# Expert routing groups of 7, 3, 4 and 2 tiles in a fused two-layer kernel

## What was changed

The groups are 7, 3, 4 and 2 tiles instead of 7, 4, 3 and 2. The slots of the first group are computed in batch 11 and its tile 0 is sent there; the second group (tiles 7 to 9) is routed in batches 13 and 14 instead of 14 and 15. Tiles 1 to 6 follow two a batch in batches 12 to 14, and tile 7 is sent in batch 15 around a root. GpSimd's roots stand before the second send of a batch, and the matmuls `positions` and VectorE's steps of the last batch are placed accordingly.

```diff
@@ -49,7 +49,7 @@
 PIECES = [(0, 2, 0, P, 0, 0), (2, 3, 0, DH, 0, 2 * P), (2, 3, DH, P, 1, 0), (3, TILES, 0, P, 1, DH)]
 SENDS = [(0, 0, P, 0), (2, DH, P, 1), (1, 0, P, 0), (3, 0, P, 1), (2, 0, DH, 0), (4, 0, P, 1)]
 LATER_TILES = [(4, 10), (10, NB)]
-GROUPS = [(0, 7), (7, 11), (11, 14), (14, NB)]
+GROUPS = [(0, 7), (7, 10), (10, 14), (14, NB)]
 QB = 32
 QUADS = NB // 4
 UNITS = P // QB
@@ -647,12 +647,12 @@
                                    mask[layer][:, bass.ds(b, 1), 0:k].broadcast_to([P, 4, k]),
                                    ALU.add).then_inc(s["bias_ready"], 1)
 
-            def scatter(t, g):
+            def scatter(t, g, choices=range(TOPK)):
                 if t == GROUPS[0][0]:
                     pool.wait_ge(scratch_out, SCRATCH_ALL)
                 if t == GROUPS[g][0]:
                     pool.wait_ge(s["r_pay"], 2 * (g + 1))
-                for c in range(TOPK):
+                for c in choices:
                     held(pool, s[f"slots_out{c}"], 16 * t)
                     pool.indirect_dma_start(slot_d[c], bass.IndirectOffsetOnAxis(dest_u[:, t, c:c + 1], 0),
                                             Y[:, t, :], None).then_inc(s[f"slots_out{c}"], 16)
@@ -693,34 +693,40 @@
             def attention_second():
                 def batch(b, i):
                     late = isinstance(b, int) and b >= NB - 4
-                    t = 2 * (b - NB + 4)
+                    t = 2 * (b - NB + 4) + 1
                     if not no(b, NB - 1):
                         pool.wait_ge(s["probs_ready"], 4 * (b + NB) + 1)
                         for u in range(UNITS - 1):
                             mask_bias(1, b + 1, u, 1 - i)
-                    if late:
+                    if no(b, NB - 1):
+                        scatter(t, 1, (0,))
+                    elif late:
                         scatter(t, 0)
                     if not no(b, NB - 1):
                         values_set(1, b + 1, 1 - i)
                         pool.wait_ge(s["probs_ready"], 4 * (b + NB) + 3)
                         mask_bias(1, b + 1, UNITS - 1, 1 - i)
+                    if not (no(b, 0) or no(b, 1)):
+                        output_rstd(b - 2, i)
+                    if no(b, NB - 1):
+                        scatter(t, 1, (1,))
+                    if no(b, NB - 5):
+                        scatter(0, 0)
                     if late and not no(b, NB - 1):
                         scatter(t + 1, 0)
-                    if not (no(b, 0) or no(b, 1)):
-                        output_rstd(b - 2, i)
                     if no(b, 0):
                         f_scale(QUADS - 1)
                     if no(b, 2):
                         f_input_rstd(QUADS - 1)
 
                 over(pool, NB, batch, 4, 6)
-                for t in range(GROUPS[1][0], GROUPS[1][1] - 1):
+                for t in range(GROUPS[1][0] + 1, GROUPS[1][1]):
                     scatter(t, 1)
+                scatter(GROUPS[2][0], 2)
                 output_rstd(NB - 2, 0)
-                scatter(GROUPS[1][1] - 1, 1)
-                scatter(GROUPS[2][0], 2)
+                scatter(GROUPS[2][0] + 1, 2)
                 output_rstd(NB - 1, 1)
-                for t in range(GROUPS[2][0] + 1, GROUPS[2][1]):
+                for t in range(GROUPS[2][0] + 2, GROUPS[2][1]):
                     scatter(t, 2)
 
             attention_first()
@@ -1065,6 +1071,9 @@
                         if u == 2 and no(b, NB - 5):
                             pe.wait_ge(s["q_ready"], 2 * (b + NB + 2))
                             positions(0, 1)
+                        if u == 2 and no(b, NB - 2):
+                            pe.wait_ge(s["q_ready"], 4 * NB)
+                            positions(1, 0)
                         if u == 2 and not first:
                             values(B - 1, 1 - i)
                         if u == 2 and not first and not no(b, NB - 2):
@@ -1081,8 +1090,6 @@
                     project(1, NB - 3, 1, False)
                     scores(1, NB - 1, 1, 1)
                     turn_probs(B - 1, 3, 0)
-                    pe.wait_ge(s["q_ready"], 4 * NB)
-                    positions(1, 0)
                     scores(1, NB - 1, 2, 1)
                     values(B - 1, 0)
                     scores(1, NB - 1, 3, 1)
@@ -1090,10 +1097,10 @@
                     project(1, NB - 2, 0, False)
                     turn_probs(B, 2, 1)
                     values_pair(B, 1)
+                    positions(2, 1)
                     turn_probs(B, 3, 1)
                     project_heads_out(1, NB - 2, 0, 4, 8)
                     values(B, 1)
-                    positions(2, 1)
                     project(1, NB - 1, 1, False)
 
                 over(pe, NB, batch, 2, 6)
@@ -1411,7 +1418,7 @@
                             input_T(1, b + 2, i)
                         if u == 1 and no(b, NB - 6):
                             route_exp(0)
-                        if u == 1 and no(b, NB - 2):
+                        if u == 1 and no(b, NB - 3):
                             route_exp(1)
 
                 def last_batch(B, n):
@@ -1424,8 +1431,8 @@
                     weights(n + 2, 2)
                     outputs(B - 1, 1, 0)
                     pair_T(B, 1)
+                    route_exp(2)
                     weights(n + 3, 3)
-                    route_exp(2)
                     weights_T(B, 2, 1)
                     outputs(B, 0, 1)
                     weights_T(B, 3, 1)
@@ -1914,10 +1921,17 @@
                             route_share(0)
                         if u == 2 and no(b, NB - 5):
                             route_positions(0, 1)
-                        if u == 1 and no(b, NB - 4):
+                        if u == 3 and no(b, NB - 5):
                             route_slots(0)
+                        if u == 0 and no(b, NB - 3):
+                            route_logits(1)
+                        if u == 3 and no(b, NB - 3):
+                            route_top(1)
                         if u == 0 and no(b, NB - 2):
-                            route_logits(1)
+                            route_share(1)
+                        if u == 3 and no(b, NB - 2):
+                            route_positions(1, 0)
+                            route_slots(1)
 
                 def out_moments(b, i):
                     moments(b + NB, i)
@@ -1926,28 +1940,24 @@
                 def last_batch(B, n):
                     biased(n, 0, 1)
                     divide(B - 1, 3)
-                    route_top(1)
-                    route_share(1)
+                    finish(NB - 4, 0)
                     out_stats(1, NB - 3, 1)
+                    out_moments(NB - 3, 1)
                     biased(n + 1, 1, 1)
-                    out_moments(NB - 3, 1)
-                    route_positions(1, 0)
-                    route_slots(1)
                     divide(B, 0)
                     biased(n + 2, 2, 1)
                     divide(B, 1)
-                    finish(NB - 4, 0)
+                    finish(NB - 3, 1)
+                    route_logits(2)
                     biased(n + 3, 3, 1)
-                    finish(NB - 3, 1)
                     divide(B, 2)
-                    route_logits(2)
+                    route_top(2)
                     divide(B, 3)
-                    route_top(2)
                     route_share(2)
+                    route_positions(2, 1)
+                    route_slots(2)
                     out_stats(1, NB - 2, 0)
                     out_moments(NB - 2, 0)
-                    route_positions(2, 1)
-                    route_slots(2)
                     finish(NB - 2, 0)
                     out_stats(1, NB - 1, 1)
                     out_moments(NB - 1, 1)
```

## The computation

```python
x = x + _L0_ffn_ref(_L0_cond_ref(x, ...), ...)      # 16 batches x 128 tokens x 128
x = x + _L1_ffn_ref(_L1_cond_ref(x, ...), ...)

def _L1_ffn_ref(h, gate_w, gate_b, W1, b1, W2, b2):
    ...
    CAP = 320
    x = h.reshape(Tt, Dm)                            # 2048 tokens
    probs = jax.nn.softmax(x @ gate_w.T + gate_b, axis=-1)
    topk_prob, topk_idx = jax.lax.top_k(probs, 2)
    for c in range(2):
        oh = one_hot(idx, E)
        pos = take_along_axis(cumsum(oh, axis=0) - 1, idx)
        keep = pos < CAP
        buf_idx = where(keep, idx * CAP + pos, n_slots)
        xbuf = zeros((n_slots, Dm)).at[buf_idx].set(x, mode='drop')
        yb = relu(xb @ W1 + b1) @ W2 + b2            # for each expert
        y = y + yb[buf_idx] * (prb * keep)
    return y
```

## The kernel as it stood

| | |
|---|---|
| Median of 3 runs | 570.86 us (570.67 to 571.24) |
| Profiled execution, its own time | 568.13 us |
| Its span | 566.4 us |
| Mean granted TensorE clock | 0.95 |
| Busy share of the span | TensorE 84%, VectorE 72%, ScalarE 67%, GpSimd 54% |

### Profiler output for the unedited kernel

How to read it: one execution, slowest core, us unless ns; L and a number is a source line. 1 busy time by engine, 2 the same in 40 slices (tenths; PEclk the granted TensorE clock), 3 DMA queues, 4 the chain that set the end, 5 groups by cost and what they waited for, 6 DMA issues and landing times.

```text
span 566.4 us, 13764 instructions
## 1 busy us (share of the span) xinstructions
PE 476.7 (84%) x3220; PEld 384.9 (68%) x3220; DVE 407.8 (72%) x2117; ACT 381.0 (67%) x1482; POOL 303.5 (54%) x368
## 2 busy tenths in 40 slices
PE   2777999999999979987899999999997049999930
PEld 1455777777777757767688888987885028878720
DVE  4989999999989986778887877798787203343403
ACT  1568888888888867665888989888885014454410
POOL 4486566746565741785344344433877603555650
PEclk9779999999999999999999999999999659999985
DMA  5361005731100000000012120000111121223118
GB/s 171 94 187 23 21 25 109 155 105 42 45 8 5 6 7 2 0 1 7 6 47 80 43 65 22 8 8 6 38 41 46 47 61 46 82 56 86 35 35 223
DMA packets 54552, 29.67 MB, mean 52 GB/s; under 512 B 19868, under 2 KB 51428, under 8 KB 54500
## 3 DMA queue, kind: packets, MB, share of 16 engines
q1 hardware_dynamic: 48052, 21.67, 15.4%
q0 software_dynamic: 2560, 4.90, 2.6%
q10 hardware_dynamic: 3888, 2.52, 1.5%
HBM read 16.07 MB, written 10.90 MB: 48 GB/s over the span
## 4 chain that ended last, share of the span: by engine, by line
PE 59%; issue 10%; DVE 9%; POOL 8%; DMA 7%; ACT 5%; SPq 1%; ACTq 0%; DVEq 0%; POOLq 0%
PE psS L898 11%; PE psA L959 8%; PE psS L1228 6%; PE psQ L869 4%; PE psO L934 4%; PE psT L916 4%; PE psQ L853 4%; DMA slot_rows<-Y,dest_u 4%; PE psQ L1218 3%; PE psO L924 2%; DVE sc L1660 2%; PE psO L925 2%; POOL wide_buf L645 2%; POOL slot_rows L657 2%; PE psO L1218 2%
## 5 line engine op out<-in xcount | busy, mean ns | idle before, releaser
L1331 ACT ACTIVATE sc<-sc,negmax 128x97 f32<-128x97 f32 (+3 forms) x512 | 179.0, 354 | 22.7 <-DVE negmax L1660 22.1
L645 POOL TENSOR_TENSOR wide_buf<-bias,mask 128x132 f32<-128x132 f32 (+3 forms) x128 | 100.2, 798 | 92.7 <-DVE pn L1675 78.8
L1660 DVE CUSTOM_DVE_ANT_0 sc<-psS,wide_buf 128x97 f32<-128x97 f32 (+3 forms) x512 | 93.6, 239 | 23.5 <-PE psS L898 20.5
L898 PE MATMUL psS<-kk,qT 128*128 128x194 f32 (+3 forms) x512 | 102.1, 320 | 7.8 <-DVE negmax L1660 7.8
L898 PEld LDWEIGHTS psS<-kk,qT 128*128 128x128 f32 x512 | 78.9, 192 | 29.1 <-issue 25.7
L1331 ACT ACTIVATION_READ_ACCUMULATOR sc<-sc,negmax 128x1 f32 x512 | 97.5, 190 | 0.0
L592 POOL TENSOR_TENSOR qrn<-qssc,half 128x9 f32<-128x9 f32 (+1 forms) x32 | 55.5, 1736 | 41.8 <-DVE qssc L1646 41.7
L1675 DVE TENSOR_TENSOR pn<-sc,rsum 128x128 f32<-128x128 f32 (+3 forms) x128 | 64.9, 507 | 6.0 <-DVE rsum L1669 0.2
L959 PE MATMUL psA<-Wo,OT 128*128 128x128 f32 (+1 forms) x496 | 61.9, 278 | 0.5 <-ACT OT L1442 0.5
L959 PEld LDWEIGHTS psA<-Wo,OT 128*128 128x128 f32 x496 | 58.8, 191 | 1.0 <-ACT OT L1442 0.7
L1687 DVE TENSOR_SCALAR OT<-psO,cols 128x512 f32<-128x512 f32 x60 | 44.6, 744 | 2.0 <-PE psO L934 1.8
(11 more groups left out here) (301 smaller groups left out, 998.8 us busy)
## 6 DMA issues: line engine op xcount, KB each, us to landing
slot_rows<-empty SPq DMA_DIRECT2D x2, 1390.0 KB, 10.3
vp_u<-vp SPq DMA_DIRECT2D x128, 8.0 KB
choice_rows<-zero_row SPq DMA_DIRECT2D x8, 256.0 KB, 2.7
wide_buf<-choice_rows SPq DMA_DIRECT2D x8, 256.0 KB, 4.9
xb<-slot_rows SPq DMA_DIRECT2D x14, 139.0 KB, 2.3
vp_u<-vp SPq DMA_DIRECT2D x64, 16.0 KB
eW<-in_L_ffn_W SPq DMA_DIRECT2D x4, 256.0 KB, 3.0
gT<-in_L_ffn_W SPq DMA_DIRECT2D x4, 256.0 KB, 3.1
```

The costliest lines, as they stand in the source:

```text
L645: pool.tensor_tensor(unit_masked(i, u).rearrange("p h e k -> p (h e) k"), unit_bias(layer, u).rearrange("p h e k -> p (h e) k"), mask[laye ...
L898: m = pe.matmul(score_bank(u, h), qT[i][:, h, u].rearrange("p m q -> p (m q)"), kk[i][:, :, 0:w], start=True, stop=True)
L1331: m = act.activation(v, v, ACT.Exp, bias=negmax[:, u, g:g + 1], scale=-1.0, accum_out=psum_row[:, u, g:g + 1])
L1660: dve.tensor_tensor_reduce(sc[u][:, h, e, :], score_bank(u, h)[:, e * WIDTH[u]:(e + 1) * WIDTH[u]], unit_masked(i, u)[:, h, e, :], -1.0, - ...
```

## Measured

Run time stayed within half a per cent, down by 0.32%.

| | before | changed |
|---|---|---|
| Median of 17 runs | 570.86 us | 568.70 us |
| Ratio, 95% interval | | 0.9968 (0.9953 to 0.9984) |
| Profiled execution, its own time | 568.13 us | 570.02 us |
| Its span | 566.4 us | 568.2 us |
| Mean granted TensorE clock | 0.95 | 0.943 |

The kernel became about 2 us faster (1.8 by the ratio, 2.2 by the medians). One execution of the changed kernel took 976.57 us; it is among the 17 and left out of the ratio. The one profiled execution of each says the opposite, so the two traces can only be compared from a common point on. Here is a row of each where they part early, the kernel before first; the last three columns are granted clock, DMA share and GB/s.

What follows compares the result with a forecast made beforehand. GpSimd's serial chain of sends was taken to set the end. One tile sooner, 2.98 us, less 0.5 us for slots and 0.2 us for attention, gave 2.3 us saved: 568.5 us, range 567.0 to 570.4 us.

Steps and rivals of the forecast that it cites:

- the head start of the sends: GpSimd's sends from batch 12 on: each later tile goes one place earlier, so the chain ends one tile sooner, worth 2.98 us.
- The pace: GpSimd's sends of tiles 7 to 15: eight tiles in 23.8 us, so 2.98 us a tile.
- The slots of the third group: VectorE's routing ahead of tile 10: slots at about 435 us, tile wanted at about 434.3 us, a loss of 0.5 us.
- The last group: Last tile's normalization, which waited 5.30 us for GpSimd before: the group has slack and moves up with the chain.
- The attention: Batches 13 and 14: about 2 us more VectorE work can delay it by some tenths, counted as 0.2 us.
- The rival: Batch 14: routing delays scores 2 us, third group's slots come at 438 us, 4.72 us landing repeats; about 572.5 us; slower 0.08.
- Everything behind the reload stays: TensorE's work after the last landing and the reload: claimed unchanged, so the 2.3 us saved would remain.

## Afterwards

### Why the prediction was right

**The main cause is the head start of the sends, and it was the term foreseen.** The prediction said that GpSimd's chain of sends sets the end, at 2.98 us a tile, and that sending each tile one place earlier ends it one tile sooner, less 0.7 us of losses. From the same point in batch 11 on, the last send ended 2.26 us sooner (64.12 us against 66.38 us), and the kernel took 0.9968 (0.9953 to 0.9984) of the time before, 568.70 us against a forecast of 568.5 us. The gain needs the earlier sends: with the new groups and the sends at their old places the kernel took 1.0026 (1.0007 to 1.0045) of the time before. The earlier sends with the old groups ended the chain 2.08 us sooner in the trace, but the time, 0.9989 (0.9970 to 1.0007), showed no gain. In a second comparison, where each kernel had thirteen more matmuls on TensorE whose result nobody reads, they did gain: 569.32 us against 571.35 us for the kernel before and 569.23 us for the full change, with the chain 1.54 us sooner than before.

How much the groups add once the sends are early stays open for the change as it is: 0.1 us by the medians of the second comparison, some 1.2 us by the ratios 0.9968 and 0.9989, whose intervals overlap, and 0.18 us and 1.81 us by the ends of the chains in two pairs of traces. With the ten count matmuls of the second group moved behind a product that needs no wait, new groups and earlier sends together took 0.9943 (0.9925 to 0.9962), and the earlier sends alone 0.9989 beside them. There the groups, with the steps that go with them, add to the gain.

**The pace held.** A send waits for the landing of the same choice of the tile before. The first sends of tiles 8 and 15 lay at 432.10 and 453.16 us in the changed kernel, 3.01 us a tile against the 2.98 us of before. The landings that the chain of waits holds from tile 10 on took 2.27 to 3.08 us in the two traces. The Trainium skill, "DMA: Bandwidth & Descriptors", section "Anatomy of one DMA", puts about 2.0 us of fixed cost on a DMA from GpSimd whatever its size, most of it the receipt of the write; for one tile's rows (128 x 139 x 4 = 71 KB) its formula gives an estimate of 2.16 us. The landings of this case lie above it, by 0.1 to 0.9 us. A send itself kept GpSimd busy for 0.96 us mostly, less than half of a landing, so what shortened the chain here was fewer tiles at its end; a faster issue was not tried.

**The slots of the third group.** The prediction had them 1.5 us sooner, at 435 us instead of 436.5 us, and took off 0.5 us for the wait. They came 1.50 us sooner from the common point (46.58 us against 48.08 us), and tile 10 found GpSimd idle for 1.05 us, of which 0.30 us is the usual space between two sends, so the wait was 0.75 us. That the 1.5 us came out so exactly is partly luck: the attention in front of the slots came 1.53 us late, and with the count matmuls moved the slots came 2.20 us sooner than before.

**The last group** was said to have slack, since its last normalization waited 5.30 us for GpSimd. It still waited 2.04 us in the changed kernel, and this group's slots came 2.14 us sooner from the common point.

**The attention was the step that missed.** The prediction gave VectorE's extra work in batches 13 and 14 "some tenths" of delay, and 0.2 us of loss. Up to its last mask addition batch 14 came 1.53 us late, and more than half of that was another engine's: the count matmuls, moved into batch 14, waited 0.68 us for ScalarE to read the query bank they write to, and took some 0.4 us themselves, ahead of the values product. With them behind the values product batch 14 came 0.84 us sooner, the third group's slots 0.70 us and the end of the chain 0.71 us, and the kernel took 0.9943 (0.9925 to 0.9962) of the time before. So up to tile 10 it was not GpSimd's chain alone that set the end in the changed kernel, but the attention and the routing in front of that tile's slots.

The total still came out, for a reason that the prediction did not have. In the place in batch 15 where the landing of a tile's first send took 4.72 us before, the changed kernel's send (425.76 us) was followed by the next tile's 3.26 us later (429.02 us), against 5.00 us before (420.58 to 425.58 us). That took up most of the delay, and tile 8 started only 0.22 us later than tile 7 had before. The traces with the thirteen added matmuls show the same, 3.29 us against 4.94 us; why the landing is slow in that place before stays open. The rival, which had the attention slip by 2 us and the slow landing come once more, for 572.5 us, met three quarters of its slip and not its landing.

**"Everything behind the reload stays" did not hold for the traced pair.** From the first transpose of the expert stage to its first output product TensorE needed 10.68 us instead of 9.32 us, because the granted clock came back to 2.4 GHz some 8.4 us instead of 5.7 us after work resumed. In the other traces this way took 8.86 to 10.59 us: 10.59 us with the new groups and the old sends, where the wait ended later than before, and 10.21 us in the kernel before with the thirteen matmuls. So no relation to an earlier end of the wait can be seen. The Trainium skill, "TensorE: Matmul & The Clock Gate", Part 1, says that a gate halves TensorE's clock when it was idle and gives it back once it is busy; the trace agrees, 0.50 in the rows of the wait and 1.00 behind it. Whether an earlier end of the wait makes the return later on average was not shown.

### What to carry to other kernels

When a serial chain of DMAs, each waiting for the one before to land, sets the end, put as many links of it as fit under the busy stage ahead; each link taken off the tail is worth at most its pitch (here 3 us, of which 2.3 us arrived at the last send and about 2 us in the time). Look at what must be ready for the earlier links, as that sets the end next, and place the small matmuls that prepare it behind a product that needs no wait: ten tiny matmuls at a wrong place held up a batch by 0.84 us. Align two traces at a point ahead of the change before comparing them, as the part in front of it differed by 3 us with identical instructions.

### What the runs showed of the hardware

The part ahead of the change, the same instructions in all kernels, ended in the traces up to 3.3 us apart (the last mask addition of batch 11 started between 388.43 and 391.75 us). The lateness goes with the mean granted clock from 200 to 280 us: 1.00 in the two traces with 388.43 and 388.97 us, 0.98 in the four with 389.84 to 390.68 us, 0.96 in the changed kernel's (391.51 us) and in that of the kernel before with the thirteen added matmuls (391.75 us). This spread is larger than the effect studied.

Filling the last part of a wait did not save TensorE's clock: in the kernel before, with 11.31 us of added matmuls and then a gap of 2.73 us, the granted clock fell from 1.00 to 0.57 in the next 5 us window while the real work ran, and the way to the first output product took 10.21 us. With the earlier sends alone the gap behind the added matmuls was 1.98 us, and the clock fell even so: 1.00 from 460 to 462 us, 0.70 in the next 2 us, then 0.50.
